# A ternary feed-forward whose rounding moves to ScalarE, and a result stored group by group

**Profiler page.** The page is one execution under the profiler, slowest core; times in us unless marked ns, Lnnn a source line. Parts: engine busy times, 40 slices in busy tenths (PEclk is TensorE's granted clock), DMA queues, the critical chain, the costliest instruction groups (busy, mean ns, idle before and its releaser), DMA issues. The chain is left out here.

```text
span 2453.9 us, 35302 instructions
## 1 busy us (share of the span) xinstructions
PE 2006.6 (82%) x12554; PEld 1505.7 (61%) x12554; DVE 1730.5 (71%) x2953; ACT 1141.7 (47%) x2260; POOL 621.9 (25%) x816
## 2 busy tenths in 40 slices
PE   4799935555588859995949999999774999999997
PEld 2599924434355538994725555544443888888886
DVE  5577768998667767866868888886365666666664
ACT  2455516434365415434616777777673222222221
POOL 3555510000253313433523454444110000000000
PEclk9899968777699979997958999999886999999998
DMA  3000010000000020003782455542244000000002
GB/s 128 16 1 1 1 54 0 1 0 0 26 5 22 20 83 24 16 1 109 237 184 42 79 90 92 94 79 45 75 146 141 1 18 18 18 18 18 18 1 69
DMA packets 100141, 122.33 MB, mean 50 GB/s; under 512 B 11392, under 2 KB 78720, under 8 KB 99456
## 3 DMA queue, kind: packets, MB, share of 16 engines
q1 hardware_dynamic: 98112, 116.60, 19.2%
q10 hardware_dynamic: 1856, 3.48, 0.4%
HBM read 73.51 MB, written 46.40 MB: 49 GB/s over the span
## 5 line engine op out<-in xcount | busy, mean ns | idle before, releaser
L2275 DVE TENSOR_REDUCE attention_negmax<-attention_psum_a 128x2 f32<-128x1024 f32 (+3 forms) x384 | 349.8, 953 | 68.9 <-PE attention_psum_a L2205 37.0
L2310 ACT ACTIVATE attention_weights<-attention_psum_b 128x512 f32<-128x512 f32 (+3 forms) x768 | 324.4, 494 | 149.9 <-PE attention_psum_b L2225 145.2
L2783 ACT ACTIVATE moe_hf<-moe_psum_hidden 128x512 f32<-128x512 f32 x176 | 105.3, 598 | 331.0 <-PE moe_psum_hidden L114 331.0
L2225 PE MATMUL attention_psum_b<-attention_qT,attention_kT 64*128 64x512 f32 (+3 forms) x768 | 218.2, 415 | 5.2 <-ACT attention_weights L2310 2.8
L2199 PE MATMUL attention_psum_a<-attention_kT,attention_qT 64*128 64x512 f32 (+3 forms) x768 | 179.6, 427 | 34.8 <-DMA attention_mask_halves<-attention_mask_a 22.4
L2225 PEld LDWEIGHTS attention_psum_b<-attention_qT,attention_kT 64*128 64x128 f32 x768 | 116.0, 187 | 104.3 <-ACT attention_weights L2310 94.8
L2240 PE MATMUL attention_psum_pv<-attention_weights,attention_v_in 128*32 128x512 f32 (+3 forms) x1536 | 161.2, 499 | 0.2
L2199 PEld LDWEIGHTS attention_psum_a<-attention_kT,attention_qT 64*128 64x128 f32 x768 | 91.0, 196 | 98.6 <-DVE attention_negmax L2275 59.9
L2159 POOL TENSOR_SCALAR_AFFINE_SELECT attention_weights<-attention_weights 128x512 f32<-128x512 f32 x128 | 81.2, 634 | 132.1 <-ACT attention_weights L2310 130.3
L2139 POOL TENSOR_SCALAR_AFFINE_SELECT attention_qT<-attention_negmax_turned 8x1024 fp32r<-8x1024 f32 x64 | 69.5, 1086 | 148.0 <-DVE attention_negmax_turned L2289 144.8
L2205 PE MATMUL attention_psum_a<-attention_mask_halves,attention_eye_halves 64*128 64x128 bf16 x1024 | 93.2, 233 | 0.0
(11 more groups left out here) (437 smaller groups left out, 6182.0 us busy)
## 6 DMA issues: line engine op xcount, KB each, us to landing
heads_turned<-qkv_parts SPq DMA_DIRECT2D x32, 512.0 KB, 4.4
attention_kT<-heads_turned SPq DMA_DIRECT2D x96, 128.0 KB, 4.7
attention_qT<-heads_turned SPq DMA_DIRECT2D x96, 128.0 KB, 7.5
values<-qkv_values SPq DMA_DIRECT2D x32, 256.0 KB, 2.8
attention_v_in<-values SPq DMA_DIRECT2D x16, 512.0 KB, 6.8
xf_turned<-after_xs SPq DMA_DIRECT2D x32, 256.0 KB, 2.0
moe_xs<-xf_turned SPq DMA_DIRECT2D x8, 1024.0 KB, 6.3
X<-in_x SPq DMA_DIRECT2D x4, 1024.0 KB, 13.1
```

The source lines that it names most:

```text
L2225: pe.matmul(ring_b[y % 3][:, 0:cols.stop - cols.start], kT[q, k, h // 2, j * P:(j + 1) * P], qT[q, k, h // 2, cols], start=True, stop=True ...
L2275: v.tensor_reduce(nm[:, f, i, 2 * p:2 * p + 2], ring_a[g % 2][:, :, 0:n_cols], AX.X, ALU.max, negate=True)\
L2310: act.activation(pt[:, x % PT, h, lo:HALF], ring_b[y % 3][:, 0:HALF - lo], ACT.Exp).then_inc(b_read.sem, 1)
L2783: act.activation(hf[:, j % 2], hid[u % RING][:], ACT.Gelu).then_inc(act_read.sem, 1)
```

**Old kernel.**

| what | us |
| --- | --- |
| median of 3 runs | 2454.53 (2453.86 to 2456.74) |
| the profiled execution | 2455.71 |
| its span | 2453.9 |
| TensorE, VectorE, ScalarE, GpSimd busy | 2006.6, 1730.5, 1141.7, 621.9 |
| VectorE busy between 420 and 473 (53 us of the ternary stage) | 50.42 |
| TensorE, ScalarE busy there | 22.75, 23.98 |
| store of X, 4 x 1 MB, median from issue to landing | 8.4 |

**Reference program.**

```python
def act_quant(x):
    scale = 127.0 / jnp.clip(jnp.max(jnp.abs(x), axis=-1, keepdims=True), 1e-05)
    return jnp.clip(jnp.round(x * scale), -128, 127) / scale
def bit_linear(x, w):          # weight_quant rounds w to -1, 0, 1 times its mean size
    return jnp.einsum('bsd,hd->bsh', act_quant(x), weight_quant(w))
h = bit_linear(layernorm(x), w1)                        # 256 -> 1024
h = depthwise_conv1d(h, conv_w, conv_b)                 # 3 taps along the sequence
x = x + jnp.tanh(g_ffn[0]) * bit_linear(silu(h), w2)    # 1024 -> 256
...
moe = wts[:, 0:1] * o0 + wts[:, 1:2] * o1 + wts[:, 2:3] * o2 + wts[:, 3:4] * o3
return x + moe                                          # 64 of 256 columns stay as they are
```

**Change tried.** In the ternary stage the next batch's first chunk is made ahead of the last batch's outputs (TensorE) and its outer taps are applied there (VectorE). The standardising of the tokens, with their maximum, is split off and moved one batch ahead, to the end of a round. VectorE still scales the hidden chunks, ScalarE now rounds them in two passes (add, subtract) with the constant as bias. A list of the uses of the two banks replaces the formula for their counts. The store stage is gone: the sync engine stores each group from the expert stage, two groups behind, and the last group tile by tile.

```diff
@@ -1039,8 +1039,16 @@
     CV = 4
     QUANT = 5 + 2 * BT
 
-    def base(t):
-        return HC * t + BT * max(t - 1, 0)
+
+    uses = [("chunk", 0, 0)]
+    for t in range(BATCH + 1):
+        if t < BATCH:
+            uses += [("chunk", t, m8) for m8 in range(1, HC)]
+        if t + 1 < BATCH:
+            uses.append(("chunk", t + 1, 0))
+        if t > 0:
+            uses += [("output", t - 1, i) for i in range(BT)]
+    use_of = {use: u for u, use in enumerate(uses)}
 
     with stage(nc, "bitnet") as (sb, ps, sem):
         xn = sb("xn", [P, BT, DIM])
...
@@ -1112,10 +1121,10 @@
                                       start=True, stop=True)
                     m.then_inc(wide_made, 1)
 
-                def output(b, u):
-                    if u == base(b + 1) + (HC if b + 1 < BATCH else 0):
+                def output(b, i):
+                    u = use_of["output", b, i]
+                    if i == 0:
                         pe.wait_ge(q2_ready, b * HC + HC)
-                    i = (u - base(b + 1)) % BT
                     pe.wait_ge(bank_used, u - 1)
                     for m8 in range(HC):
                         m = pe.matmul(bank[u % 2][:, 0:DIM], q2[:, m8, i * P:(i + 1) * P],
...
@@ -1126,8 +1135,10 @@
                     turn_tokens(0, i)
                 for t in range(BATCH + 1):
                     new, old, coming = t < BATCH, t > 0, t + 1 < BATCH
+                    if t == 0:
+                        chunk(0, 0)
                     if new:
-                        for m8 in range(3):
+                        for m8 in range(1, 3):
                             chunk(t, m8)
                     if old:
                         turn_max(t - 1)
...
@@ -1141,9 +1152,11 @@
                             turn_tokens(t + 1, 2 * m8 - 7)
                         if new:
                             chunk(t, m8)
+                    if coming:
+                        chunk(t + 1, 0)
                     if old:
                         for i in range(BT):
-                            output(t - 1, base(t) + (HC if new else 0) + i)
+                            output(t - 1, i)
 
             @block.scalar
             def _(act):
...
@@ -1183,6 +1196,16 @@
                     if b:
                         act.wait_ge(scaled, b * HC)
                     act.copy(r2b[:], wide[:]).then_inc(r2b_ready, 1)
+
+                def quantise_hidden(b, m8):
+                    if b == 0 and m8 == 0:
+                        act.wait_ge(magic_ready, 2)
+                    act.wait_ge(scaled, b * HC + m8 + 1)
+                    act.activation(hs[:, b % 2, m8], hs[:, b % 2, m8], ACT.Identity, bias=magic[:, 0:1]).then_inc(rounded, 1)
+                    act.wait_ge(rounded, b * HC + m8 + 1)
+                    if b and m8 == 0:
+                        act.wait_ge(bank_made, use_of["output", b - 1, BT - 1] + 1)
+                    act.activation(q2[:, m8], hs[:, b % 2, m8], ACT.Identity, bias=magic[:, 1:2]).then_inc(q2_ready, 1)
 
                 for i in range(BT):
                     high(0, i)
...
@@ -1200,6 +1223,7 @@
                         silu(t, 1)
                     if old:
                         copy_scale(t - 1)
+                    hidden = list(range(HC)) if old else []
                     for m8 in range(4, HC):
                         if coming:
                             high(t + 1, 2 * m8 - 8)
...
@@ -1207,14 +1231,19 @@
                         if new:
                             silu(t, m8 - 2)
                             tap1(t, m8)
+                        for q in hidden[:(1, 2, 2, 2)[m8 - 4]]:
+                            quantise_hidden(t - 1, q)
+                            hidden.pop(0)
                     if new:
                         silu(t, HC - 2)
+                    for q in hidden:
+                        quantise_hidden(t - 1, q)
 
             @block.vector
             def _(v):
                 v.wait_ge(taps_in, 32)
 
-                def quantise(b):
+                def normalise(b):
 
                     s = QUANT * b
                     if b:
...
@@ -1223,7 +1252,12 @@
                         n = b * BT + i
                         v.tensor_scalar(xn[:, i], G["X"][:, n, :], G["MEAN"][:, n:n + 1], G["RSTD"][:, n:n + 1],
                                         ALU.subtract, ALU.mult).then_inc(quant_steps, 1)
-                    s += BT
+                    v.wait_ge(quant_steps, s + BT)
+                    v.tensor_reduce(am[:], xn[:], AX.X, ALU.max, apply_absolute_value=True).then_inc(quant_steps, 1)
+
+                def quantise(b):
+
+                    s = QUANT * b + BT + 1
                     v.wait_ge(quant_steps, s)
 
                     def link(ins):
...
@@ -1232,7 +1266,6 @@
                         ins.then_inc(quant_steps, 1)
                         v.wait_ge(quant_steps, s)
 
-                    link(v.tensor_reduce(am[:], xn[:], AX.X, ALU.max, apply_absolute_value=True))
                     link(v.tensor_scalar(am[:], am[:], 1e-5, None, ALU.max))
                     link(v.reciprocal(rq[:], am[:]))
                     link(v.tensor_scalar(rq[:], rq[:], 127.0, None, ALU.mult))
...
@@ -1285,15 +1318,8 @@
                     v.wait_ge(r2b_ready, b + 1)
                     v.tensor_tensor(hs[:, b % 2, m8], hs[:, b % 2, m8], r2b[:], ALU.mult).then_inc(scaled, 1)
 
-                def quantise_hidden(b, m8):
-                    if m8 == 0:
-                        scale_hidden(b, 0)
-                    if m8 + 1 < HC:
-                        scale_hidden(b, m8 + 1)
-                    v.wait_ge(scaled, b * HC + m8 + 1)
-                    v.tensor_scalar(q2[:, m8], hs[:, b % 2, m8], MAGIC, MAGIC, ALU.add, ALU.subtract).then_inc(q2_ready, 1)
-
-                def outputs(b, u):
+                def outputs(b):
+                    u = use_of["output", b, 0]
                     v.wait_ge(r2_steps, b * 5 + 5)
                     for i in range(BT + 1):
                         if i < BT:
...
@@ -1306,13 +1332,17 @@
                             v.wait_ge(bank_used, u + i)
                             v.bn_stats(G["STAT"][:, n, :], G["X"][:, n, :]).then_inc(out_used, 1)
 
+                for i, value in enumerate((MAGIC, -MAGIC)):
+                    v.memset(magic[:, i:i + 1], value).then_inc(magic_ready, 1)
+                normalise(0)
                 quantise(0)
                 for i in range(BT):
                     low(0, i)
+                normalise(1)
                 for t in range(BATCH + 1):
                     new, old, coming = t < BATCH, t > 0, t + 1 < BATCH
-                    if new:
-                        conv(t, 0)
+                    if t == 0:
+                        conv(0, 0)
                     if old:
                         larger(t - 1, HC - 1)
                     if new:
...
@@ -1332,16 +1362,18 @@
                         if new:
                             conv(t, m8 - 1)
                             larger(t, m8 - 2)
-                        for q in hidden[:(1, 2, 2, 2)[m8 - 4]]:
-                            quantise_hidden(t - 1, q)
+                        for q in hidden[:(2, 2, 2, 2)[m8 - 4]]:
+                            scale_hidden(t - 1, q)
                             hidden.pop(0)
                     if new:
                         conv(t, HC - 1)
                         larger(t, HC - 2)
-                    for q in hidden:
-                        quantise_hidden(t - 1, q)
+                    if t + 2 < BATCH:
+                        normalise(t + 2)
+                    if coming:
+                        conv(t + 1, 0)
                     if old:
-                        outputs(t - 1, base(t) + (HC if new else 0))
+                        outputs(t - 1)
                 v.wait_ge(out_used, TILES)
 
 
...
@@ -2687,6 +2719,7 @@
         flat = lambda ap: ap.rearrange("p o d -> p (o d)")
         buffers = {"A": A, "B": B, "C": C}
         src = D["XT"].rearrange("(g i) p s t -> g i p s t", i=GT)
+        yv, stored = D["y"].rearrange("(n p) d -> p n d", p=P), sem("stored")
 
         with nc.Block() as block:
             @block.sync
...
@@ -2697,8 +2730,19 @@
                     sp.dma_start(xs[:, k].bitcast(F32).rearrange("p s c (i t) -> p (s c) i t", i=GT),
                                  src[bass.ds(g, 1)].rearrange("o i p s t -> p s (o i) t")).then_inc(xs_in[k], 16)
 
+                def store(g, i, n):
+                    out_read.done(sp, OUTS * g + OUTS - GT + i + n)
+                    t = slice(GT * g + i, GT * g + i + n)
+                    sp.dma_start(yv[:, t], G["X"][:, t]).then_inc(stored, 16)
+
                 for g in range(GROUPS):
+                    if g >= 2:
+                        store(g - 2, 0, GT)
                     load(g, g % 2)
+                store(GROUPS - 2, 0, GT)
+                for i in range(GT):
+                    store(GROUPS - 1, i, 1)
+                sp.wait_ge(stored, 16 * (GROUPS - 1 + GT))
 
```

(27 more changed lines are left out.)

**After the run.** The kernel needs nearly the same time, 0.42% less.

| | before | after |
| --- | --- | --- |
| median of 15 runs, us | 2456.74 (2452.69 to 2464.71) | 2448.47 (2435.98 to 2456.12) |
| the profiled execution's span | 2453.9 | 2443.3 |
| VectorE, ScalarE busy | 1730.5, 1141.7 | 1710.4, 1211.0 |
| ternary stage, first standardising to last statistics | 287.4 | 289.5 |
| expert stage, first matmul to last addition | 563.5 | 562.5 |

The ratio of after to before is 0.9958, with an interval of 0.9947 to 0.9970: 10.3 us faster, between 7 and 13. The two spans differ by 10.6 us. The table shows that the end gives 12.9 us and the ternary stage takes 2.1 us of it back.

A forecast was written before the change was run, and what follows sets the result against it. VectorE bounds the ternary feed-forward and ScalarE was expected to become the bound there; the end is bare storing. 2454.5 + 6 (ternary stage) - 11.5 (store) = 2449 us, range 2441 to 2456.

The forecast's parts named there:

- The store: End of the program: storing by groups leaves one tile after the last addition, saving 11.5 of 15.4 us.
- the last tile of 128 tokens: End of the program: the one 128 KB tile left to store, estimated at 4 us.
- ScalarE as the new bound of the middle rounds: Ternary feed-forward: ScalarE needs over 8 us a chunk; VectorE's saved 5 us a batch come back as waits.
- The last rounded chunk: Ternary feed-forward, each batch: it arrives 2 to 3 us later than before the change.
- The tail: Last batch's rounding, nothing else running: moving it to ScalarE costs some 5 us once.
- The terms given for the 5 us: Tail: sixteen ScalarE passes of 1.06 us against eight times about 1.75 us on VectorE.
- The ternary stage: Whole stage, rounding on ScalarE and new order together: +6 us, by estimate.
- the new order: Ternary stage: next batch's standardising, about 5 us, falls into waits; the 1.99 us first-chunk wait is partly filled.

**Why the prediction had the right time and sign, and a change too small.**

The forecast was 2449 us, 6 us lost in the ternary stage and 11.5 gained at the end; the median came out at 2448.47. The main cause of the gain is the store of the result: with the store moved into the expert stage and nothing else changed, the kernel was 13.0 us faster (2444.26 us, ratio 0.9947). Before, 4.19 MB were stored behind the last addition with nothing else running, 15.4 us to the end of the span; stored by groups, 2.5 us are left there, and the expert stage keeps its length (563.8 us against 563.5 with the store alone moved).

- **The store was forecast at 11.5 us and gave 12.9.** The size was off, not the mechanism. The forecast kept 4 us for storing the last tile of 128 tokens. It takes 2.5: the last store is issued at 2440.8, right behind the last addition, and a transfer of 128 KB lands 1.7 us after its issue (the median of the last four).

- **ScalarE as the new bound of the middle rounds was right.** The forecast was that two rounding passes a chunk fill ScalarE, so that VectorE waits for it. In the kernel after the change ScalarE has no gap between chunks, and a chunk takes 8.2 us instead of 7.8 although VectorE has 1.2 us less to do in it. The last rounded chunk was forecast 2 to 3 us later; in the second batch's round it came 40.4 us behind the round's third chunk instead of 38.5, 1.9 us later. A pass with a constant bias took 1.15 us, where 1.06 had been assumed from the absolute value. With the rounding alone moved to ScalarE, in the old order, the kernel was 15.7 us slower (2472.12 us). VectorE did the same in a single instruction of 0.69 us, against 1.22 us for its scaling by a second tensor; the next instruction started 0.60 and 1.14 us behind their starts. The Trainium skill, page "VectorE: DVE Perf Modes", section "Mode 2×_2P — use both read ports for one tensor", says that a one-source fp32 instruction in SBUF runs at twice the rate and one with two tensors cannot; the trace agrees. The work that was moved away was thus VectorE's cheap part, and it became two full passes.

- **The tail was forecast at +5 us and cost 4.3, and both numbers hold some luck.** The tail is the rounding of the last batch, with no new batch beside it, and its outputs. Eight scalings on VectorE follow each other and the rounding on ScalarE ends the stretch: the outputs start 19.2 us after the first scaling instead of 14.1 (632.99 - 613.81 against 629.52 - 615.47), 5.1 us later. The terms given for the 5 us, sixteen passes of 1.06 against eight times 1.75, make only 3: the passes started 1.11 us apart on average, and the first waited 1.3 us for a scaled chunk. The outputs, which the change leaves as they are, were 1.1 us shorter in that profile, because of TensorE's clock. TensorE had been idle for 20.3 us when they began (15.1 before); the granted clock then stood at 0.50, its lower level of 1.2 GHz, for the first 2.6 us of them instead of 4.9, and the 64 matmuls took 8.4 us instead of 9.5. With the ternary stage alone changed it stood there for 6.0 us, the matmuls took 10.1 us, and the tail cost 6.0 us.

- **The ternary stage was forecast at +6 us and cost 2.1 (3.4 with the old store beside it).** The step that failed is the sum of the rounding on ScalarE and of the new order, in which the tokens are standardised one batch ahead and the next batch's first chunk is made ahead of the outputs. They were taken as separate terms, with VectorE's waits coming back in full. Each by itself was near: 2 to 3 us in each of three batches and 5 in the tail make 11 to 14 us for the rounding, which alone cost 14.2 (301.6 us against 287.4), and the +6 then leaves 5 to 8 for the order, which alone gained 6.0 (281.5 us). Together they cost 4.8 to 6.1 us less than the sum of the two. Of this, 3.7 us arise up to the second batch's maximum, where the rounding cost 4.2 us in the old order and 0.5 in the new one. Standardising and the next batch's first chunk, 7.4 us of VectorE's work, lie there where VectorE waits for the last rounded chunk, and the waits from that round's outputs to the maximum are 3.3 us with the order and 8.4 without it. One batch later, where no standardising is left to lie there, the rounding cost 3.0 and 2.8 us, so there is no such saving. The 1.3 us between 2.1 and 3.4 are the clock in the tail: the two kernels have the same code there.

- **The change was forecast too small.** Both misses lie on the same side: the forecast fall was 5.5 us, the ratio of the timed runs (0.9958) makes it 10.3 and the two medians 8.3. The time itself came within a microsecond by luck, because the kernel before, from which the forecast started at 2454.53, has a median of 2456.74 over 15 runs.

- **The fourth batch's round grew by 1.4 to 1.7 us** in all four kernels with a changed ternary stage, and the traces show two causes. With the rounding on ScalarE, VectorE waits 11.7 to 11.9 us in this round instead of 5.8, and has 4.8 us less of rounding to do. With the new order alone VectorE waits 0.8 us longer for the third and fourth output and 0.8 us longer for the next maximum, and TensorE's clock stands behind it. TensorE had been idle for 12.2 us (12.5 before) when the outputs began, and the granted clock stayed at 0.50, which is 1.2 GHz, for the first 5.6 us of them instead of 4.0; the same 64 matmuls took 9.85 us instead of 9.11. At the next maximum the clock was back at 0.50, where it had been at 1.00 before. What is left open is why it rose later there.

**What to carry to other kernels.**

The time between the last computing instruction and the end of the span (15.4 us here) is bare time: finished rows can be stored from a stage that leaves the DMA engines idle. Before work is moved from a busy engine to an idler one, count its passes there within the stretch that counts; an engine that is half idle over the program can be full in it. A reordering that fills waits is worth most where another edit makes waits, so the two are not to be summed as separate terms: look, seam by seam, for whether there is work left to put into the wait.

**What the runs showed of the hardware.**

An in-place Identity pass of ScalarE with a bias tile took 1.13 to 1.16 us for 128x1024 from SBUF, against 1.06 us for Abs on the same shape. In the tail the second pass over a chunk, which waits for the first, started 1.16 to 1.18 us behind it; the next chunk's first pass, which waits for neither, started 1.06 us behind the second. So the dependence cost about 0.1 us. The timed runs of one kernel scatter by 12 us before and 20 us after (15 runs each), more than the whole effect: the ternary stage's 2 to 3 us could be read only from the stretches of the profiles.
